# A merged expert and scan phase with its block chain reordered: norm behind the experts by feature, one hop to a slot, scans placed by half lanes

**Profiler page.** One profiled execution on the slowest core, in us unless ns is written; L12 is line 12 of the kernel. 1 busy time (PEld: TensorE's weight loads), 2 busy tenths in 40 slices (PEclk: granted clock), 3 DMA queues, 4 the chain that ended last, 5 costly groups with the idle time before them and its releaser, 6 DMA issues. The chain is left out here.

```text
span 1965.1 us, 42044 instructions
## 1 busy us (share of the span) xinstructions
PE 1698.9 (86%) x16336; PEld 1328.0 (68%) x16336; DVE 1163.6 (59%) x2948; ACT 903.2 (46%) x1594; POOL 559.4 (28%) x469
## 2 busy tenths in 40 slices
PE   6999999999999894997977878355889999999996
PEld 5888888888888683775755656023367777778885
DVE  0024434443444574233867858794488889789985
ACT  4533333323332443555765656332355556556652
POOL 1233423342333402801855756651000000000000
PEclk9999999999999897999997888587999999999998
DMA  2000000000000204322533535244121121212111
GB/s 88 21 1 25 21 4 24 24 20 4 24 24 20 90 1 144 108 81 86 162 114 98 152 95 123 71 111 135 59 88 45 51 83 46 88 45 89 61 73 45
DMA packets 73956, 129.98 MB, mean 66 GB/s; under 512 B 13456, under 2 KB 40208, under 8 KB 71320
## 3 DMA queue, kind: packets, MB, share of 16 engines
q1 hardware_dynamic: 73516, 127.66, 20.8%
q10 hardware_dynamic: 300, 0.41, 0.1%
HBM read 125.28 MB, written 2.77 MB: 65 GB/s over the span
## 5 line engine op out<-in xcount | busy, mean ns | idle before, releaser
L544 POOL TENSOR_TENSOR g_sb_squares_sum<-g_sb_squares_sum,at_sb_qT 128x512 f32<-128x512 f32 x64 | 81.8, 1279 | 309.9 <-ACT at_sb_qT L475 309.9
L1971 ACT ACTIVATE re_sb_z<-re_ps_misc 128x512 bf16<-128x512 f32 x192 | 107.5, 594 | 131.6 <-PE re_ps_misc L1785 87.7
L1444 DVE TENSOR_TENSOR_SCAN mo_ps_a<-mo_ps_a,mo_sb_bx 128x512 f32<-128x512 f32 x128 | 149.8, 1215 | 29.1 <-POOL mo_sb_bx L1257 19.1
L1257 POOL TENSOR_TENSOR mo_sb_bx<-mo_sb_dtx,mo_sb_bs 128x1024 f32<-128x1024 f32 x64 | 152.2, 2381 | 29.9 <-DVE mo_ps_a L1444 26.3
L1437 DVE TENSOR_TENSOR mo_ps_h<-mo_ps_h,mo_sb_gate 128x512 f32<-128x512 f32 x100 | 69.5, 695 | 142.3 <-ACT mo_ps_h L1291 142.3
L1266 POOL TENSOR_TENSOR mo_sb_y<-mo_sb_y,mo_sb_hc 128x1024 f32<-128x1024 f32 x45 | 107.1, 2380 | 103.4 <-DVE mo_sb_hc L1460 72.1
L1872 PE MATMUL re_ps_out<-re_sb_up,re_sb_W 128*128 128x256 f32 x512 | 122.6, 384 | 1.0 <-ACT re_sb_W L1956 0.9
L1361 ACT ACTIVATE mo_ps_a<-mo_sb_dt,mo_sb_decay 128x512 f32<-128x512 f32 x128 | 86.8, 690 | 77.6 <-DVE mo_sb_hc L1460 48.7
L506 DVE COPY at_sb_state<-at_ps_state_sum 128x128 f32<-128x128 f32 x64 | 18.6, 290 | 168.8 <-PE at_ps_state_sum L420 168.8
L1872 PEld LDWEIGHTS re_ps_out<-re_sb_up,re_sb_W 128*128 128x128 f32 x512 | 97.1, 193 | 20.5 <-issue 6.0
L515 DVE SCALAR_TENSOR_TENSOR g_sb_gated<-at_ps_out,at_sb_nw,g_sb_gated 128x512 f32 x64 | 48.0, 751 | 94.3 <-ACT at_sb_qT L475 94.3
(11 more groups left out here) (258 smaller groups left out, 4660.5 us busy)
## 6 DMA issues: line engine op xcount, KB each, us to landing
re_sb_b_all<-re_b SPq DMA_DIRECT2D x16, 2048.0 KB, 8.0
mo_sb_bs<-mo_bc SPq DMA_DIRECT2D x64, 256.0 KB, 3.8
mo_sb_cs<-mo_bc SPq DMA_DIRECT2D x64, 256.0 KB, 4.3
mo_sb_gate<-mo_gates SPq DMA_DIRECT2D x36, 256.0 KB, 3.2
mo_sb_w<-in_w_dram SPq DMA_DIRECT2D x10, 640.0 KB, 9.5
at_sb_w<-in_qkv_w_dram SPq DMA_DIRECT2D x18, 256.0 KB, 3.0
...
```

The source lines that it names most:

```text
L1257: nc.gpsimd.tensor_tensor(bx[l % 2][:, :, :], dtx[:, :, :], bs[l % NS][:, :].unsqueeze(1).broadcast_to([P, KD, BLK]), ALU.mult).then_inc(b ...
L1444: nc.vector.tensor_tensor_scan(a[d][:, :], a[d][:, :], bx[l % 2][:, d, :], 0.0, ALU.mult, ALU.add).then_inc(scanned, 1)
L1971: nc.scalar.activation(z[:, n, :, 4 * j:4 * j + 4, :], misc[j % 2][:, :].rearrange("p (r a t) -> p a r t", r=4, a=2), ACT.Copy).then_inc(S ...
```

**Timings so far.**

| | us |
|---|---|
| median of 3 runs | 1951.35 (1949.29 to 1952.52) |
| the profiled execution, its own time | 1966.93 |
| span of the profiled execution, first to last instruction | 1965.1 |
| busy in the span: PE 1698.9 (86%), DVE 1163.6 (59%), ACT 903.2 (46%), POOL 559.4 (28%) | |
| mean granted TensorE clock | 0.940 of full |

**Computes.**

```python
x = LN(x + lightning_attention(x))
x = LN(x + moe(x))           # 16 routed experts (top 4), 2 shared, width 176, plus x itself: 2x + branch
x = LN(x + ssm(x))           # the state-space layer below
x = LN(x + retrieval(x))

def ssm(x):                  # 256 features, 16 states
    dt_r, Bm, Cm = split(x @ W_xproj.T + b_xproj)          # 128, 16, 16 columns
    dt = softplus(dt_r @ W_dt.T + b_dt)
    h[t] = exp(dt[t] * A) * h[t-1] + dt[t] * Bm[t] * x[t]  # per feature and state, along the sequence
    return sum over the 16 states of h * Cm
```

**Patch.** Only `blend_phase` and its constants change. The counts of jobs, lanes, blocks and DMAs stay.

- **Norm by feature.** The chain no longer turns. DVE adds 2x to `acc` straight into `xT` (`residual`, o=2). PE makes the mean with a matrix of 1/256 (`mean`, o=3), DVE subtracts it (`centre`, o=3), ACT squares (o=4), PE makes the variance the same way (o=5), ACT takes the root as Ln and Exp (`roots`, o=5), DVE refines it in three steps in `spare` and scales (`normalize`, o=6). Low-rank products, dt and softplus follow in the slots they had; `times` goes from o=11 to o=12.
- **Order in a slot.** On PE chain and end of a block come ahead of the slot's jobs instead of behind them. On ACT `low(k-2)` comes first in slot k, instead of `low(k-1)` last. On DVE `residual`, `normalize`, `times` and the end's stages come between `gated` and the lanes. `cut_x` moves from o=14 to o=0 (ACT) and o=1 (DVE), its low part to a part of another buffer.
- **Half lanes.** A list gives 0, 1 or 2 halves to each slot (`HALVES_AT`), from o=15. The last block's 32 halves go two to a slot from slot 115 on.
- **The sums.** POOL adds one lane later than before. From lane 41 on (the first in slot 104 or later) PE makes the sums, before from lane 48.
- **More banks.** From half 80 on the factors use the 2 banks of `a` and 2 of `ps_h`, 4 in turn.
- **The end of a block.** It takes 11 slots: `y` already holds the residual, ACT copies the turned bank to `x`, DVE takes statistics from there, ACT's root is Ln and Exp, without table loads.

```diff
+START = 15
+HALVES_AT = (2, 1, 1, 1, 2, 1, 0, 2, 2, 2, 1, 1, 0, 2, 2, 1, 2, 1, 2, 0, 1, 0, 2, 1, 2)
+PE_FROM = next(h // KD for h in range(0, KD * LANES, KD) if HALF_SLOT[h] >= JOBS + 4)
+FREE_FROM = next(h for h in range(0, KD * LANES, KD) if HALF_SLOT[h] >= JOBS + 2)
-CHAIN_USES = ("branch0", "branch1", "flip0", "flip1", "rank", "bc", "dt0", "dt1")
+CHAIN_USES = ("mean", "var", "rank", "bc", "dt0", "dt1")
...
+        def ring(h):
+            if h < FREE_FROM:
+                return a[h % KD], h - KD
+            n = (h - FREE_FROM) % (2 * KD)
+            if h < FREE_FROM + 2 * KD:
+                return (a + ps_h)[n], h - KD if n < KD else None
+            return (a + ps_h)[n], h - 2 * KD
...
+                def mean(i, use, of):
+                    spare_is_free(i, use)
+                    for c in range(KD):
+                        last = nc.tensor.matmul(spare[:, :], mean_of[:, :], of(c), start=(c == 0), stop=(c == KD - 1))
+                    last.then_inc(spare_full, 1)
...
                 for k in range(BLEND_SLOTS):
-                    if k + 1 < JOBS:
-                        rows(k + 1)
-                    if 1 <= k <= JOBS:
-                        rest(k - 1)
-                    if 2 <= k < JOBS + 2:
-                        sums(k - 2)
                     i, o = chain_at(k)
-                    if o == 2:
+                    if o == 3:
                         pe.wait_ge(kept, (i + 1) * KD)
-                        turn(i, 0, branch, "branch")
+                        mean(i, "mean", lambda c: M.xT[:, c, block_of(i)])
                     if o == 5:
-                        pe.wait_ge(normed, NORM["chain", i] + 1)
-                        flip(i, 0, "flip")
+                        pe.wait_ge(squared, i + 1)
+                        mean(i, "var", lambda c: log[:, c, :])
...
+                    if k + 1 < JOBS:
+                        rows(k + 1)
+                    if 1 <= k <= JOBS:
+                        rest(k - 1)
+                    if 2 <= k < JOBS + 2:
+                        sums(k - 2)
+                    for h in halves(k - 1):
+                        if h % KD == KD - 1 and h // KD >= PE_FROM:
+                            gather_y(h // KD)
...
+                    if 2 <= l < PE_FROM + 2:
+                        add_y(l - 2)
...
+                def squares(i):
+                    act.wait_ge(spare_free, SPARE[i, "mean"] + 1)
+                    nc.scalar.activation(log[:, :, :], M.xT[:, :, block_of(i)], ACT.Square).then_inc(squared, 1)
+                def roots(i):
+                    act.wait_ge(spare_full, SPARE[i, "var"] + 1)
+                    nc.scalar.activation(e[:, 0, :], spare[:, :], ACT.Ln, bias=eps[:, 0:1]).then_inc(root_step, 1)
+                    act.wait_ge(root_step, 2 * i + 1)
+                    nc.scalar.activation(e[:, 1, :], e[:, 0, :], ACT.Exp, scale=-0.5).then_inc(root_step, 1)
...
+                    if 2 <= k <= JOBS + 1:
+                        low(k - 2)
                     if k < JOBS:
                         relu(k)
+                    for h in mine[:1]:
+                        factors(*divmod(h, KD))
                     if 1 <= k <= JOBS:
                         high(k - 1)
-                    if 1 <= k <= JOBS:
-                        low(k - 1)
+                    for h in mine[1:]:
+                        factors(*divmod(h, KD))
...
+                def residual(i):
+                    dve.wait_ge(summed, (i + 1) * FTILES)
+                    for d in range(KD):
+                        x = M.xT[:, d, block_of(i)]
+                        nc.vector.scalar_tensor_tensor(x, x, 2.0, acc[d][:, :], ALU.mult, ALU.add).then_inc(kept, 1)
+                def centre(i):
+                    dve.wait_ge(spare_full, SPARE[i, "mean"] + 1)
+                    x = M.xT[:, :, block_of(i)]
+                    nc.vector.tensor_tensor(x, x, spare[:, :].unsqueeze(1).broadcast_to([P, KD, BLK]), ALU.subtract
+                                            ).then_inc(spare_free, 1)
+                def normalize(i):
+                    dve.wait_ge(root_step, 2 * i + 2)
...
+                    then(nc.vector.scalar_tensor_tensor(spare[:, :], spare[:, :], LN_EPS, root_of, ALU.add, ALU.mult))
+                    then(nc.vector.tensor_tensor(spare[:, :], spare[:, :], root_of, ALU.mult))
+                    then(nc.vector.scalar_tensor_tensor(spare[:, :], spare[:, :], 3.0, root_of, ALU.subtract, ALU.mult))
+                    nc.vector.scalar_tensor_tensor(x, x, -0.5, spare[:, :].unsqueeze(1).broadcast_to([P, KD, BLK]),
+                                                   ALU.mult, ALU.mult).then_inc(spare_free, 1)
...
                     if k < JOBS:
                         gated(k)
+                    if o == 2:
+                        residual(i)
+                    if o == 6:
+                        normalize(i)
+                    if o == 12:
+                        times(i)
...
+                    for h in mine:
+                        scan(*divmod(h, KD))
+                    for h in mine:
+                        weigh(*divmod(h, KD))
...
                     if o == 3:
+                        centre(i)
```

More of the change, by code:

```diff
@@ L998, in blend_phase @@
         xH = [s.sb(f"xH{n}", [P, KD, BLK], FP32R) for n in range(2)]
-        xL = M.xL
+        xL = [M.xH[:, 1, n * KD * BLK:(n + 1) * KD * BLK].rearrange("p (k t) -> p k t", k=KD) for n in range(2)]
         b1 = s.sb("b1", [P, FTILES])
@@ L1056, in tiles_of, with halves @@
             return slice(i * 4 + 2 * half, i * 4 + 2 * half + 2)
-        def adds(l):
-            return l // STATES * (STATES - 1) + l % STATES
+        def halves(k):
+            return [h for h in range(LANES * KD) if HALF_SLOT[h] == k]
+        def ring(h):
[5 more added lines that the diff above has]
+            return (a + ps_h)[n], h - 2 * KD
         def chain_at(k):
@@ L1107, in _ @@
                         load_gate(k)
-                    if k - 2 in LANE_AT:
-                        load_lane(LANE_AT[k - 2])
+                    for h in halves(k - 2):
+                        if h % KD == 0:
+                            load_lane(h // KD)
             @block.tensor
@@ L1182, in gather_y @@
                 def gather_y(l):
[L1183 to L1184 removed]
+                    i, n = divmod(l, STATES)
+                    first = l == PE_FROM or n == 0
+                    if first and i == PE_FROM // STATES:
                         pe.wait_ge(kept, NBLK * KD)
+                    elif first:
+                        pe.wait_ge(y_kept, KD * (i - PE_FROM // STATES))
                     pe.wait_ge(weighed, (l + 1) * KD)
@@ L1358, in factors @@
                         act.wait_ge(decay_step, 2)
-                    if u >= 2:
-                        act.wait_ge(weighed, u - 1)
-                    nc.scalar.activation(a[d][:, :], dt[i % 2][:, d, :], ACT.Exp, scale=decay[:, d, n:n + 1]
+                    if before is None:
+                        act.wait_ge(low_ready, JOBS)
+                    elif before >= 0:
+                        act.wait_ge(weighed, before + 1)
+                    nc.scalar.activation(bank[:, :], dt[i % 2][:, d, :], ACT.Exp, scale=decay[:, d, n:n + 1]
                                          ).then_inc(a_ready, 1)
-                def keep_y():
-                    act.wait_ge(y_sum, STATES)
-                    for d in range(KD):
-                        nc.scalar.activation(y[1][:, d, :], acc[d][:, :], ACT.Copy).then_inc(y_kept, 1)
                 cut_x(0)
@@ L1458, in weigh @@
-                    dve.wait_ge(scanned, l * KD + d + 1)
-                    to = y[i % 2] if own_y else hc[l % 2]
-                    nc.vector.tensor_tensor(to[:, d, :], a[d][:, :], cs[l % NS][:, :], ALU.mult).then_inc(weighed, 1)
-                def residual(i, half, use, of):
-                    dve.wait_ge(spare_full, SPARE[i, f"{use}{half}"] + 1)
-                    x = M.x[:, tiles_of(i, half), :]
-                    nc.vector.scalar_tensor_tensor(x, x, of, spare[:, :].rearrange("p (t d) -> p t d", t=2),
-                                                   ALU.mult, ALU.add).then_inc(spare_free, 1)
-                    dve.wait_ge(spare_free, SPARE[i, f"{use}{half}"] + 1)
-                    for t in range(2):
-                        n = i * 4 + 2 * half + t
-                        then(nc.vector.bn_stats(M.stats[:, n, :], M.x[:, n, :]))
@@ new lines, in keep_y, with y_stats @@
+                def keep_y(i):
+                    dve.wait_ge(y_sum, STATES * (i + 1) - PE_FROM)
+                    begun = STATES * i < PE_FROM
+                    if begun:
+                        dve.wait_ge(y_added, PE_FROM)
+                    for d in range(KD):
+                        to = y[i % 2][:, d, :] if begun else M.xT[:, d, block_of(i)]
+                        nc.vector.tensor_tensor(y[i % 2][:, d, :], acc[d][:, :], to, ALU.add).then_inc(y_kept, 1)
+                def y_stats(i):
```

(14 more changed lines are left out.)

214 lines of the change are left out of this document (100 added, 114 removed).

**Forecast.** No engine was full in block 2; the chain's hops were taken to bound the phase. Gains of 12, 22 and 24 in blocks 1 to 3 and 7 in the tail gave 1966.9 - 65 - 15.6 = 1886 us, range 1860 to 1925.

**Effect.** Run time went down by 2.5%.

The changed kernel takes 1906.89 us (median of 4 runs, 1898.28 to 1907.96) against 1951.93 for the kernel before (median of 4, 1949.29 to 1961.29): ratio 0.9751, 95% interval 0.9708 to 0.9794. It is faster by 45 us; forecast were 1886 and a range of 1860 to 1925. The profiled execution took 1907.96 us, its span 1906.2.

A forecast was written before the change was run, and what follows sets the result against it.

The forecast's parts named there:

- 1966.9 - 65 - 15.6: Whole run: profiled time, less summed gains of 65, less the profiled execution's 15.6 us above the median, gives 1886 us.
- Four places at 1.3: 5 us: Heads of TensorE's slots 5, 7, 8, 9: new waits for chain operands, 1.3 us each, 5 us a block.
- 33.6 + 2 + 5: Slots 3 to 10: 33.6 us of TensorE products and jobs, 2 for ScalarE's softplus, 5 for head waits.
- 90: Block 2: VectorE's work falls from 94.8 to 90 us by its list of removed and added instructions.
- VectorE against GpSimd: Rival, chance 0.12: `times` slowed beside GpSimd, 7 us a chain, 22 for three chains, 1908 us.
- at nothing: `cut_x` moved to slots with spare work on ScalarE and to VectorE's slot 1: no cost.
- The new chain norm, 3.3 us: VectorE's new norm in the chain: 3.3 us, one operand from PSUM, so free of the shut-out with GpSimd.
- dt: Lanes start three slots behind `times`, so the first scan's 4.41 us wait is covered by the block before's halves.
- the mixture of two, one and no halves: VectorE outside slots 3 to 10: averages above TensorE's 3.03 us a job, with neighbouring slots levelling out.
- Tail, 132 forecast: Stretch behind job 99: 56 + 62 + 14 = 132 us against 138.6, a gain of 7.
- gaps-stay rival: Rival, chance 0.12: new slot heads on TensorE open as many gaps as the old order, gain 23, 1928 us.
- The clock did not fall: Rival, chance 0.05: waits at slot heads hold TensorE at 1.2 GHz through blocks 1 to 3, about 2096 us.

The follow-up runs named there:

- the PSUM form: The changed kernel with the four VectorE passes of `times` done by halves through the PSUM bank `spare`: 1895.04 us, ratio 0.9693 to the kernel before.

**Why the prediction was right, and where its steps failed.**

The time fell inside the range and the sign was right; the point was 21 us too low. That splits into 3.4 us of the phase (61.6 gained for 65 forecast), 2.7 of the stretches around it, and 15.6 that I took off at the end, less the 1.1 by which the changed kernel's profiled execution stands above its median. That the phase came within 3.4 us is luck in part: block 1 was priced 8.9 us too dear, blocks 2 and 3 8.7 and 4.2 too cheap. Block 1's 89.1 us also lie under the 92 that the prediction had named as a sign of being wrong.

- **"1966.9 - 65 - 15.6" failed, and it is the largest error.** The step assumes that what the profiled execution lost against the median lies outside what the change removes. The traces speak against that. What lies outside the phase, which no run changed, took 1397.2 us in the profile that I worked on and 1391 to 1400 in all fourteen traces, so at most 6 to 7 of the 15.6 us can have lain there. Before with the chain first, profiled at 1949.67, had a phase of 555.4; the profile that I worked on had 567.9. So most of the surplus lay in the phase whose gaps I counted as gain, and was taken off twice. In which of its blocks it lay is open, since no trace of the kernel before at its median was taken.
- **Block 1, 98 forecast, 89.1.** "Four places at 1.3: 5 us" was too dear: TensorE was idle for 2.5 us in the whole block. Slots 3 to 10 took 35.9, 36.7 and 35.1 us in blocks 1 to 3 against 33.6 + 2 + 5 forecast. The 33.6 (products beside jobs) fits, slot 10 cost 1.5 more than its product, and heads cost next to nothing: 0.9 us a block, all of it in slot 7.
- **Block 2, 102 forecast, 110.7; block 3, 97 and 101.2.** VectorE's "90" was counted at undisturbed durations. The rival "VectorE against GpSimd" had the mechanism and a fair price: 7 us a chain against 5.2 to 5.3 in slot 12 of blocks 2 and 3, and nothing in block 1. By the rule of the Trainium skill cited there (page "SBUF — State Buffer", section "Who interferes with whom"), the last three passes of `times` should collide and the PSUM form should not. The two runs agree (9.7 us, then 5.6), with the part of the rule on who starts first: of the three, the one that began ahead of GpSimd's pass (at 1009.15) took its undisturbed 1.23 us, and it was GpSimd's pass that grew to 3.11. The first of the four, with one operand in SBUF, was long as well (2.00). The rival had 0.12 because I set it as one outcome of the whole; it was a term of the sum. That term also lacked the end's norm, which I named as still long and did not price (4.1 and 4.2 us in its slots of blocks 2 and 3, 16.4 of phase when removed, of which 3.3 are not its own), and `cut_x`, "at nothing": moving it off VectorE took 2.7 off slot 1 of block 2, because that slot has no VectorE time to spare once GpSimd is beside it.
- **The new chain norm, 3.3 us, free of the lock:** right. TensorE waited 0.9 us for `normalize` at the head of slot 7 of block 2.
- **dt:** right; no scan waits behind `times`, slot 13 is 4.0.
- **Halves:** the sum credited the mixture of two, one and no halves with filling VectorE's slots. It did, and whole lanes were 12 us faster all the same. Halves kept GpSimd busy in slot 12, which whole lanes shortened by 5.4 and 5.2 us in blocks 2 and 3; slots 20 to the block's end gave 5.1 and 5.2 more, and slots 13 to 19 took 6.1 and 6.0 back. I looked at VectorE's sum and not at what GpSimd would do in the slots of two-operand passes.
- **Tail, 132 forecast, 131.3:** right in sum; its parts were 50.1, 67.2 and 14.0 for 56, 62 and 14. Pitch 3.43 as forecast.
- **The order on TensorE** stood in my sum only as a cost. The runs show that nearly all the gain needs it. The number came out near for a reason that I had in part: I credited the removal of the norm and of dt's wait, and with both gone but the jobs first block 2 still takes 124.1 us, as before the change, and block 3 116.0.

The gaps-stay rival did not come: 8.5 us of waits for `high` in block 2. The clock did not fall; it was 0.92 or more in all blocks, above before's 0.90 and 0.86.
